# Scores behind both halves of the state products, y history behind the predictions, in a fast-weight recurrence

**Profiler page.** One profiled execution on the slowest core, in us unless ns is written; L12 is line 12 of the kernel. 1 busy time (PEld: TensorE's weight loads), 2 busy tenths in 40 slices (PEclk: granted clock), 3 DMA queues, 4 the chain that ended last, 5 costly groups with the idle time before them and its releaser, 6 DMA issues. The chain is left out here.

```text
span 1941.4 us, 87081 instructions; the slowest of 8 cores (1928.8 to 1941.4 us)
## 1 busy us (share of the span) xinstructions
PE 1632.9 (84%) x38481; PEld 1033.1 (53%) x38481; DVE 708.0 (36%) x2417; ACT 461.5 (24%) x2065; POOL 453.3 (23%) x708
## 2 busy tenths in 40 slices
PE   4479725657999999999999989999999999999598
PEld 1245413334665666566666656666656656665442
DVE  2635356862233332323233322333233333323243
ACT  1124314001222222222222212222221222222144
POOL 0000011404331313233231413233331314131010
PEclk8569756557999999999999999999999999999689
DMA  1000000010000000000000000000000000000100
GB/s 29 0 1 2 5 1 9 15 27 14 7 9 9 8 8 8 9 7 9 8 9 9 8 8 8 9 9 9 8 8 8 9 8 8 8 8 6 25 1 11
DMA packets 48790, 17.58 MB, mean 9 GB/s; under 512 B 35638, under 2 KB 48006, under 8 KB 48414
## 3 DMA queue, kind: packets, MB, share of 16 engines
q1 hardware_dynamic: 48414, 12.01, 3.2%
HBM read 5.93 MB, written 1.47 MB: 4 GB/s over the span
## 5 line engine op out<-in xcount | busy, mean ns | idle before, releaser
L1789 PE MATMUL rec_bank<-rec_state,rec_h_diag 128*4 128x128 f32 x7968 | 311.1, 273 | 23.1 <-ACT rec_h_diag L1612 5.5
L1836 PE MATMUL rec_bank<-rec_state_turned,rec_y_diag 128*4 128x128 f32 x7936 | 279.0, 273 | 19.0 <-DVE rec_state_turned L1597 13.1
L1512 POOL COPY rec_h_cols<-rec_h_diag 128x16 f32<-128x16 f32 x248 | 52.3, 211 | 960.0 <-PE rec_bank L1801 959.9
L1749 PE MATMUL rec_bank<-rec_c_own,rec_d_row 128*32 128x32 f32 (+8 forms) x4984 | 227.7, 270 | 19.0 <-DVE rec_d_row L1706 18.8
L1789 PEld LDWEIGHTS rec_bank<-rec_state,rec_h_diag 128*4 128x4 f32 x7968 | 179.4, 86 | 81.1 <-ACT rec_h_diag L1612 71.6
L1836 PEld LDWEIGHTS rec_bank<-rec_state_turned,rec_y_diag 128*4 128x4 f32 x7936 | 168.5, 86 | 66.5 <-DVE rec_y_diag L1695 46.0
L1461 POOL TENSOR_TENSOR rec_c_own<-rec_c_raw,rec_sel_row 128x512 f32<-128x512 f32 (+15 forms) x256 | 184.7, 731 | 0.2 <-POOL rec_w_end L1470 0.2
L1602 ACT ACTIVATE rec_h_row<-rec_bank 16x128 f32<-16x128 f32 x248 | 66.3, 267 | 455.8 <-PE rec_bank L1808 455.8
L1749 PEld LDWEIGHTS rec_bank<-rec_c_own,rec_d_row 128*32 128x32 f32 x4984 | 104.8, 108 | 82.1 <-DVE rec_d_row L1706 36.2
L1602 ACT ACTIVATE rec_y_row<-rec_bank 8x64 f32<-8x64 f32 x248 | 53.0, 214 | 369.6 <-PE rec_bank L1858 369.6
L1706 DVE TENSOR_TENSOR rec_d_row<-rec_bank,rec_slope_rows 128x128 f32<-128x128 f32 x248 | 72.4, 292 | 135.7 <-PE rec_bank L1853 75.4
(11 more groups left out here) (365 smaller groups left out, 2542.9 us busy)
## 6 DMA issues: line engine op xcount, KB each, us to landing
rec_d_rows<-rec_d_row SPq DMA_DIRECT2D x992, 2.0 KB
rec_y_rows<-rec_y_row SPq DMA_DIRECT2D x248, 2.0 KB
rec_h_rows<-rec_h_row SPq DMA_DIRECT2D x248, 8.0 KB
tok_xin<-in_x_dram SPq DMA_DIRECT2D x2, 512.0 KB, 5.3
rec_ab_col<-between_ab SPq DMA_DIRECT2D x2, 512.0 KB
rec_c_raw<-between_c_windows SPq DMA_DIRECT2D x64, 8.0 KB
moe_wr<-in_L_ffn_W_dram SPq DMA_DIRECT2D x2, 512.0 KB
tab_p_all<-between_ab SPq DMA_DIRECT2D x1, 512.0 KB, 5.9
```

Of the source, the lines that this page charges most:

```text
L1749: mm = e.matmul(bank[q][grp(j), 32 * (k + lo):32 * (k + hi)], drow[:, t % 2, 32 * j:32 * j + 32], Cm[q][:, SLOTS[k] + lo:SLOTS[k] + hi, :] ...
L1789: mm = e.matmul(psP[low(j, 4), :], hdiag[:, own:own + 4], SM[par][:, hf, 2 * j + u, :], start=(j > 0 and hf == 0 and u == 0), stop=(hf == ...
L1836: e.matmul(psB[low(2 * hf + v, 4), :], ydiag[:, v, 4 * u:4 * u + 4], SMT[par][:, 2 * u + v, hf, :], start=(u == 0), stop=False)
```

**Old kernel.**

- median of 3 runs: 1946.28 us (1936.06 to 1948.49)
- profiled execution, its own time: 1943.16 us
- its span, slowest core: 1941.4 us (other cores from 1928.8)
- TensorE matmul busy: 1632.9 us, 84%
- TensorE weight load busy: 1033.1 us, 53%
- VectorE / ScalarE / GpSimd busy: 708.0 / 461.5 / 453.3 us
- state products L1789: 7968 matmul records, 311.1 us busy
- scores L1801: 3984 records, 85.9 us
- history product L1818: 996 records, 73.6 us
- predictions product L1822: 1992 records, 102.7 us

**Task.**

```python
def _mlp(params, z):
    W0, W1, P0, P1 = params
    h = z @ W0 + z @ P0
    h = jax.nn.silu(h)
    return h @ W1 + h @ P1

def loss_fn(params, kk, vv):
    pred = _mlp(params, kk)
    return jnp.mean((pred - vv) ** 2)

def step(carry, xs):
    cp, cm = carry
    k_t, v_t, q_t, a_t, th_t, e_t = xs
    g = jax.vmap(jax.grad(loss_fn))(cp, k_t, v_t)
    s = lambda c: c[:, :, None]
    nm = jax.tree_util.tree_map(lambda m, gg: m * s(e_t) - s(th_t) * gg, cm, g)
    np_ = jax.tree_util.tree_map(lambda p, m: p * (1.0 - s(a_t)) + m, cp, nm)
    out_t = jax.vmap(_mlp, in_axes=(0, 0))(np_, q_t)
    return (np_, nm), out_t
_, ys = jax.lax.scan(step, (cur_p, cur_m), xs)
```

**Modification.** The two state halves now run one after another, and the scores follow them; the separate wait for the new state before the scores goes, as the second half has the same. On VectorE the scaling of psP comes before the weighing of the scores. In psY the predictions product opens the sum and the history product closes it.

```diff
--- before.py
+++ after.py
@@ -1683,11 +1683,11 @@
                         e.tensor_tensor(ap(hsp, 0, [64, 2], [1, 4], [32, 2]), ap(hdiag, 0, [HSTEP, 2], [4 * HSTEP, 4], [2 * HSTEP, 2]),
                                         om[:, :, :].rearrange("p h (j u) -> p h j u", u=2), ALU.subtract).then_inc(sloped, 1)
 
+                    e.wait_ge(forward, t + 1)
+                    e.tensor_tensor(prow[:, :, :], psP.rearrange("p (m d) -> p m d", m=2), ab_row[:, :, t].unsqueeze(2).to_broadcast([128, 2, D]), ALU.mult).then_inc(rowed, 1)
                     e.wait_ge(scored, t + 1)
                     e.tensor_tensor(scm[:, :].rearrange("p (b s) -> p b s", s=2), psSc.rearrange("p (b s) -> p b s", s=2),
                                     w[:, i, :].unsqueeze(2).to_broadcast([128, B, 2]), ALU.mult).then_inc(weighed, 1)
-                    e.wait_ge(forward, t + 1)
-                    e.tensor_tensor(prow[:, :, :], psP.rearrange("p (m d) -> p m d", m=2), ab_row[:, :, t].unsqueeze(2).to_broadcast([128, 2, D]), ALU.mult).then_inc(rowed, 1)
                     if t == L:
                         continue
 
@@ -1788,19 +1788,14 @@
                                 own = HSTEP * (4 * j + 2 * u + hf) - 2 * u
                                 mm = e.matmul(psP[low(j, 4), :], hdiag[:, own:own + 4], SM[par][:, hf, 2 * j + u, :],
                                               start=(j > 0 and hf == 0 and u == 0), stop=(hf == 1 and u == 1))
-                        if hf:
-                            mm.then_inc(forward, 1)
-                            break
-
-                        if new_base:
-                            e.wait_ge(new_state, 4 * c)
-                        if t:
-                            e.wait_ge(h_kept, t)
-                        for f in range(2):
-                            for g in QUAD:
-                                mm = e.matmul(psSc[grp(g), :], Hcol[par][:, f, 2 * g:2 * g + 2, :].rearrange("p b k -> p (b k)"),
-                                              ap(hdiag, HSTEP * f, [2 * HSTEP, B], [1, 2]), start=(f == 0), stop=(f == 1))
-                        mm.then_inc(scored, 1)
+                    mm.then_inc(forward, 1)
+                    if t:
+                        e.wait_ge(h_kept, t)
+                    for f in range(2):
+                        for g in QUAD:
+                            mm = e.matmul(psSc[grp(g), :], Hcol[par][:, f, 2 * g:2 * g + 2, :].rearrange("p b k -> p (b k)"),
+                                          ap(hdiag, HSTEP * f, [2 * HSTEP, B], [1, 2]), start=(f == 0), stop=(f == 1))
+                    mm.then_inc(scored, 1)
 
                     if t < L:
                         if t:
@@ -1812,14 +1807,14 @@
                         turn_state(c, 1)
 
                     halves = (slice(0, D), slice(D, 2 * D))
+                    e.wait_ge(rowed, t + 1)
+                    for m in range(2):
+                        for o in halves:
+                            e.matmul(psY[o, :], prow[:, m, :], sel_st[:, :], start=(m == 0), stop=False)
                     e.wait_ge(weighed, t + 1)
                     landed(e, y_in, Y_DMA, t)
                     for o in halves:
-                        e.matmul(psY[o, :], Yrow[par][:, :], scm[:, :], start=True, stop=False)
-                    e.wait_ge(rowed, t + 1)
-                    for m in range(2):
-                        for o in halves:
-                            mm = e.matmul(psY[o, :], prow[:, m, :], sel_st[:, :], start=False, stop=(m == 1))
+                        mm = e.matmul(psY[o, :], Yrow[par][:, :], scm[:, :], start=False, stop=True)
                     mm.then_inc(y_ready, 1)
                     if last > 1:
                         add_gradient(t - 1, 1, min(last, LATER))
```

**Effect.** New time over old: 0.9967, so close to no change.

| | before | after |
|---|---|---|
| median | 1939.74 us (22 runs) | 1931.87 us (22 runs) |
| ratio to before | | 0.9967, 95% interval 0.9951 to 0.9983 |
| span of the slowest core, profiled execution | 1941.4 us | 1930.7 us |
| TensorE matmul / weight load busy | 1632.9 / 1033.1 us | 1627.5 / 1064.4 us |

The kernel became faster by 0.33%, some 6.4 us (3.3 to 9.5 us by the interval). The two medians lie 7.9 us apart; the ratio leaves out three slow executions of the changed kernel, in which the cores of one die ran longer at a lower granted clock.

What follows compares the result with a forecast made beforehand. The chain of one step, TensorE, a small VectorE product, then TensorE again, was taken to bound the kernel. From 1946.3 us, -5 us (plain steps) and -3 us (stalls) gave 1938, taken as 1940 us, range 1926 to 1956.

Steps and rivals of the forecast that it cites:

- The total: Whole kernel: 1946.3 us less 8 us is 1938, taken as 1940 us; within 1% given 0.79.
- The scores no longer interrupt the state products: Scores leave their place between the state product halves: `forward` and the 128x128 VectorE product come 0.13 us earlier per step.
- The history product behind the predictions product: In psY, four history matmuls now in the chain add an estimated 0.11 us per step, at most 0.16 us.
- The two together: Per step, -0.13 us from the scores and +0.11 us from the history product: -0.02 us, times 249 steps -5 us.
- The weighing of the scores behind the scaling is no new wait: On VectorE, score weighing behind the 128x128 product takes 0.17 us, ends near 1001.64 and adds no new wait.
- Late landings of the y row hidden behind the predictions: History product stalls, 15 occasions, 10.4 us in 191 steps: perhaps 0.2 us of each hidden, -3 us over the run.
- The way to slower that was named: History product costs 0.16 us plus 0.04 us wait: step 0.07 us longer, +17 us, 1963 us; slower by over 1% given 0.09.

**Why the prediction was right on the time and wrong on its parts.**

- **The total.** Forecast were 8 us less, taken as 6 us, within 1%. Measured are 6.4 us less (0.33%, interval 0.17% to 0.49%). The size and the side were right, and the size by luck: the two terms that made it up, 5 us from the plain steps and 3 us from late landings, came to about 1 us and to nothing that could be shown, and over half of the gain lies where the sum had no term. The time itself, 1940 us, was 8 us above the measured 1931.87 us, mostly since it started from 1946.28 us, the median of three runs, where 22 runs give 1939.74 us.
- **The scores no longer interrupt the state products: -0.13 us per step.** This held: the VectorE scaling of the state products starts 1.12 us after the first of them and not 1.24 us, 0.12 us earlier.
- **The history product behind the predictions product: +0.11 us per step.** This held as well. With the history product moved alone, the spread of y, the VectorE operation that waits for the last of these products, came at 2.16 us and not 2.05 us, and the kernel took 1959.7 us, 0.85% over before.
- **The two together: -0.02 us times 249, -5 us.** This step missed by the size of its terms. In nanoseconds, over the plain steps of eight cores, 0.121 us is won at the front and 0.118 us given back; the median plain step is 4.660 us before and 4.656 us after, which is about 1 us over the run and not 5 us. A difference of 0.02 us between terms read to 0.01 us was no base for 5 us.
- **The weighing of the scores behind the scaling is no new wait.** True only because the history product moved too. With the scores moved alone, TensorE waited for the weighing, the products into y began at 1.55 us and not 1.47 us, the plain step was 4.74 us, and the kernel took 0.38% more than before. Each half of the change alone makes the kernel slower, together they cancel in the plain step.
- **What was not foreseen: the first step of each chunk, the main cause that could be shown.** It fell from 11.75 to 11.51 us, 15 times: 3.6 us, over half of the measured 6.4 us. Before, the scores waited for the whole new state ahead of the state transposes, which need only part of it, and TensorE's weight loads stood still for 0.32 us; after, the transposes go first and begin 0.1 us sooner than the scores did. The diff had this in plain sight, since the wait that it removes stood only there. With the kernel before and nothing but the transposes put ahead of that wait, the chunk start took 11.55 us and the kernel 1937.23 us, ratio 0.9979 (0.9963 to 0.9994), some 4 us less. Half of those 0.20 us is the earlier start; the other half is that the scores take 0.15 us ahead of the second half of the state products and took 0.25 us ahead of the transposes, for which no reason is shown.
- **Late landings of the y row hidden behind the predictions: -3 us.** This was not confirmed. The idle time before the history product did fall from 13.0 to 4.8 us per core, but part of it came back at the next product that needs a transfer, the one with the h row: 2.0 to 4.9 us. (The sum itself took 15 late occasions in 191 steps for those of the whole run; at 0.2 us each the 249 steps would give 4 us.) And with the wait for the y row put ahead of the predictions again, the idle time rose to 11.7 us while the kernel took 1933.79 us, ratio 0.9956, no more than the change's 0.9967 within the intervals. That leaves room for a saving of 2.3 us at most, an estimate from the two intervals. An idle total is not a saving.
- **What stays open.** 6.4 us less 3.6 us, and less 1 us of the plain steps, leaves 1.8 us, less than half the width of the total's interval (3.1 us), with no cause shown. In the profiled executions the surplus, what a core's steps take beyond the median of their place in the chunk, was 22.1 us per core before and 17.8 us after; with the transposes alone put ahead it was 21.1 us, with the wait for the y row put ahead of the predictions 18.4 us. Either half of the change alone brought it as low, 16.4 us with the scores moved and 17.8 us with the history product moved, so it can be put down to neither, and the measure itself is good to some 2 us only. TensorE's granted clock stood at 0.50 for 5.3 us per core in these steps before and for 3.1 us after. Single executions, of cores that range from 17.7 to 26.2 us before, don't settle what of this is due to the change.
- **The way to slower that was named**, 0.16 us for the history product and 0.04 us for its wait, did not come about: from the first predictions matmul to the spread of y it is 0.57 us after (992.85 to 993.42) against 0.46 us before (1001.65 to 1002.11), 0.11 us more and not 0.20 us.

**What to carry to other kernels.**

In a chain of strictly dependent steps, write down one clock from the first product to the last for the plain step, and then do the same for each kind of step that the code treats specially: what cancels in 230 plain steps may leave most of its gain in 15 special ones. Two moves that each make the kernel slower alone can cancel when made together, so judge them as one order and not as a sum. When idle time before one instruction falls, look at the next instruction that needs a transfer before counting it.

**What the runs showed of the hardware that was not expected.**

**The order of satisfied waits.** Two variants of the changed kernel wait for the y row ahead of the predictions product, which then has three waits: two for the landing and one for the VectorE operation that scales the state products. With the landing waits first and the wait for VectorE last in the program, it started 0.43 us after the start of the VectorE operation that released it; with the VectorE wait first, 0.35 us (1007.97 to 1008.32). Late transfers are an unlikely reason: over the plain steps of all eight cores the median start is 1.56 us and 1.47 us behind the first state product, and from the issue of the y row it is 2.08 us in the one and 1.99 us in the other, so at least half of the rows had landed by 1.99 us; and the 0.43 us hardly vary, as the tenth and the ninetieth percentile are 0.436 and 0.439 us. The profile does tell the two apart. From 700 to 1750 us on the slowest core it puts the idle time of the weight load before this product down to no releaser in 138 steps and to the y row's transfer in 53 with the landing waits first, and to the VectorE operation in 176 with the VectorE wait first. Over the run that order cost about 1% (1.0051 against 0.9956). Why is open. The Trainium skill, "Perfetto Trace Analysis", section "Identifying Dependency Chains", says that further wait conditions of an instruction may be put into instructions of their own ahead of it; that fits three waits being more than one thing in the queue, and no run here shows where the 0.09 us go.

**A late transfer can cost twice.** In one step of the kernel before, the y row landed late, and TensorE stood still for 1.55 us. The stretches around it (us, PE busy, PEld, DVE, ACT, POOL, granted clock, DMA share, GB/s), and the timeline's row of the history product:

```profile
824.00:825.20 1.20, 0.52 (x16) 0.53 (x20) 0.00 (x0) 0.00 (x0) 1.20 (x1) 1.00 0.01 3
825.20:826.00 0.80, 0.80 (x17) 0.50 (x20) 0.17 (x1) 0.24 (x2) 0.41 (x1) 0.57 0.01 3
826.00:827.00 1.00, 1.00 (x33) 0.82 (x27) 0.14 (x1) 0.00 (x0) 0.00 (x0) 0.50 0.00 0
827.00:828.00 1.00, 1.00 (x23) 0.51 (x12) 0.02 (x1) 0.00 (x0) 0.00 (x0) 0.50 0.00 0
828.00:829.00 1.00, 1.00 (x23) 0.62 (x19) 0.29 (x1) 0.21 (x1) 0.00 (x0) 0.64 0.06 16
829.00:830.00 1.00, 0.87 (x45) 0.62 (x40) 0.37 (x2) 0.29 (x2) 0.00 (x0) 1.00 0.01 1
```

```profile
824.68 0.29 PE L1818 MATMUL rec_bank<-rec_sc,rec_y_rows 128*64 128x16 f32 x4 [1.55 <-DMA rec_y_rows<-rec_y_row]
```

The granted clock went to 0.50, 1.2 of 2.4 GHz, after the idle time and stayed there for about 3 us. The step took 7.75 us where its place has 4.66 us. The spread of y came 1.57 us late (at 825.24 us, 3.62 us behind the first state product at 821.62 us, and not 2.05 us), so half of the surplus of 3.1 us is the idle time, and the other half came in the stretch at the lower clock. The Trainium skill, "TensorE: Matmul & The Clock Gate", section "HAM oscillation — how this bites in real kernels", tells of waits for transfers between bursts of matmuls, longer ones than this, that bring the clock down again; the trace agrees that such a wait can do it, with an idle stretch of 1.55 us. It need not: on the same core 1.48 us of idle time before the same product, at 1198.99 us, were followed by a granted clock of 1.00, and 1.70 us, at 1790.50 us, by 0.50. Such steps are few: those 1.70 us were the longest idle time before this product on that core.
